# Second layer: causal product by running sums of K-V outer products, roots by a power on POOL, bias in PE's sum

### What is the reference?

```python
xn = layernorm(x)                                  # eps 1e-5
def proj(W): return (xn @ W).reshape(b, t, 16, 8).transpose(0, 2, 1, 3)
Q, K, V = feature(proj(Wq)), feature(proj(Wk)), proj(Wv)   # feature(x) = x + 1 if x > 0 else exp(x)
Z = 1.0 / (einsum('bhtd,bhtd->bht', Q, cumsum(K, axis=1)) + 1e-6)  # axis 1: the heads
unnorm = causal_dot_product(Q, K, V)               # out[t] = Q[t] @ sum_{s<=t} K[s]^T V[s]
attn = (unnorm * Z[..., None]).transpose(0, 2, 1, 3).reshape(b, t, 128) @ Wo + bo
ffn = (gelu(xn @ U1 @ V1 + b1) @ U2) @ V2 + b2     # rank 32, hidden 512
x = x + attn + ffn
```

### What was edited?

The product is now formed with the tokens on the partitions. For each tile POOL forms K times V for every head, 8 x 8 products, 1,024 columns in all; PE multiplies them with a triangular matrix of ones, so that each token's row holds the sums over the tokens up to it, and for the second tile of a sequence adds the sum of the first one by a matrix of ones; DVE multiplies the sums by Q out of PSUM (`read_out`) and adds up the eight products of each (`fold`). Q, K and V come from one matmul of 384 columns for each tile, with the columns of Wq and Wk put into another order by POOL. The denominator is a scan over the heads, a product and a sum, inverted in 64 columns. The attention's rows are turned by PE before the output projection. The variance's root is a power of -0.5 on POOL, and ACT scales and shifts x and y with it, in place of DVE. bo (with b2 of the feed-forward branch added to it early, as before) comes in by a matmul of one row into the output's sum. The addition of beta to x moves from POOL to DVE and to an earlier stage. POOL issues half of the gathers ahead of its first outer product and the rest between the later ones. The loops of this stage are unrolled.

```diff
@@ block.gpsimd @@
...
+            def roots(m, w):
+                pool.wait_ge(s_mv_ready, m)
+                chain.mark(pool.tensor_scalar(ve12[:, 0:w], mv12[:, 0:w, 1], 1e-5, None, ALU.add))
+                if m > 1:
+                    pool.wait_ge(s_n_ready, GT * m)
+                    pool.wait_ge(s_yn_ready, min(m, GROUPS - 2))
+                chain.wait()
+                chain.mark(pool.tensor_tensor(rstd12[:, 0:w], ve12[:, 0:w], minus_half[:, 0:w], ALU.pow))
+                chain.wait()
+                chain.mark(pool.tensor_tensor(nmr[:, 0:w], mv12[:, 0:w, 0], rstd12[:, 0:w], ALU.mult))
+                chain.wait()
+                pool.tensor_scalar(nmr[:, 0:w], nmr[:, 0:w], -1.0, None, ALU.mult).then_inc(s_norm_ready, 1)
+            def outer(n, q):
+                pool.wait_ge(s_f_ready, 2 * n + q // 2 + 1)
+                if n:
+                    pool.wait_ge(s_cum_done, GT * (n - 1) + (q | 1) + 1)
+                else:
+                    pool.wait_ge(s_xc_ready, GROUPS)
+                cols = slice(P * q, P * q + P)
+                shape = [P, DH, H, DH]
+                pool.tensor_tensor(KV[:, q, :].rearrange("p (d h e) -> p d h e", d=DH, h=H),
+                                   FE[n % 2][:, 1, cols].rearrange("p (d h a) -> p d h a", d=DH, a=1).broadcast_to(shape),
+                                   V[n % 2][:, cols].rearrange("p (a h e) -> p a h e", a=1, h=H).broadcast_to(shape), ALU.mult).then_inc(s_kv_ready, 1)
+            for t in range(TILES // 2):
+                gather(t)
+            outer(0, 0)
+            outer(0, 1)
+            roots(1, 3 * GT)
+            outer(0, 2)
+            base(2)
+            outer(0, 3)
+            for n in range(1, GROUPS):
+                m = n + 1
+                outer(n, 0)
+                outer(n, 1)
+                if m < GROUPS:
+                    roots(m, 2 * GT if m + 2 < GROUPS else GT)
+                if n <= 4:
+                    gather(TILES // 2 + GT * (n - 1))
+                    gather(TILES // 2 + GT * (n - 1) + 1)
+                outer(n, 2)
+                outer(n, 3)
+                if m + 1 < GROUPS:
+                    base(m + 1)
+                if n <= 4:
+                    gather(TILES // 2 + GT * (n - 1) + 2)
+                    gather(TILES // 2 + GT * (n - 1) + 3)
@@ block.tensor @@
...
-            def scores(g, p, q):
...
-            def values(g, p, q):
...
+            def projected(n, q):
+                i = 2 * GT * n + q
+                if i > 1:
+                    pe.wait_ge(s_a_free, i - 1)
+                mm(bank[q % 2][:, 0:3 * P], xnT[:, n % 2, P * q:P * q + P], wqkv[:, :], start=True, stop=True).then_inc(s_a_done, 1)
+            def low_rank(n):
+                mm(bank[7][:, :], u1_sb[:, :], xnT[:, n % 2, :], start=True, stop=True).then_inc(s_u_done, 1)
+            def hidden_rows(n, c):
+                i = 2 * GT * n + GT + c
+                pe.wait_ge(s_a_free, i - 1)
+                rows = slice(RANK * c, RANK * c + RANK)
+                mm(bank[c % 2][:, :], v1_sb[rows, :], PT[rows, :], start=True, stop=True).then_inc(s_a_done, 1)
+            def back_rank(n):
+                pe.wait_ge(s_pt_ready, n + 1)
+                pe.wait_ge(s_a_free, 2 * GT * n + 2 * GT)
+                for c in range(FC):
+                    last = mm(bank[7][RANK * c:RANK * c + RANK, :], u2_sb[:, c, :], Hf[:, c, :], start=True, stop=True,
+                              tile_position=(0, RANK * c))
+                last.then_inc(s_qf_done, 1)
+            def running(g, q):
+                pe.wait_ge(s_kv_ready, GT * g + q + 1)
+                if GT * g + q > 1:
+                    pe.wait_ge(s_prod_ready, GT * g + q - 1)
+                for w in range(2):
+                    cols = slice(512 * w, 512 * w + 512)
+                    last = mm(pair[q % 2][:, cols], causal[:, :], KV[:, q, cols], start=True, stop=q % 2 == 0)
                 if q % 2:
...
+                    for w in range(2):
+                        cols = slice(512 * w, 512 * w + 512)
+                        last = mm(pair[1][:, cols], ones_sq[:, :], KV[:, q - 1, cols], start=False, stop=True)
+                last.then_inc(s_cum_done, 1)
...
+            def combined(g):
+                pe.wait_ge(s_attnT_ready, g + 1)
+                pe.wait_ge(s_qf_ready, g + 1)
+                for q in range(GT):
+                    cols = slice(P * q, P * q + P)
+                    mm(bank[6][:, cols], ones_sq[0:1, :], bo_bc[0:1, :], start=True, stop=False)
+                    mm(bank[6][:, cols], QfT[g % 2][:, cols], v2_sb[:, :], start=False, stop=False)
+                    last = mm(bank[6][:, cols], attnT[:, cols], wo_sb[:, :], start=False, stop=True)
+                last.then_inc(s_y_done, 1)
+            for n in range(GROUPS + 1):
+                g = n - 1
+                if n < GROUPS:
+                    turned_rows(n)
+                    pe.wait_ge(s_n_T, n + 1)
+                    projected(n, 0)
+                    projected(n, 1)
+                if g > 0:
+                    attended(g - 1)
+                if g >= 0:
+                    running(g, 0)
+                if n < GROUPS:
+                    projected(n, 2)
+                    projected(n, 3)
+                if g > 0:
+                    combined(g - 1)
+                if g >= 0:
+                    running(g, 1)
+                if n < GROUPS:
+                    low_rank(n)
+                    pe.wait_ge(s_pt_ready, n + 1)
                     for c in range(FC):
...
+                        hidden_rows(n, c)
+                if g >= 0:
+                    running(g, 2)
+                if n < GROUPS:
+                    back_rank(n)
+                if g >= 0:
+                    running(g, 3)
+            attended(GROUPS - 1)
+            combined(GROUPS - 1)
@@ block.scalar @@
...
+            def evicted(n, q):
+                act.wait_ge(s_a_done, 2 * GT * n + q + 1)
+                if n:
+                    act.wait_ge(s_f_ready, 2 * (n - 1) + q // 2 + 1)
+                cols = slice(P * q, P * q + P)
+                qk = bank[q % 2][:, 0:2 * P].rearrange("p (f c) -> p f c", f=2)
+                nc.scalar.activation(EX[:, :, cols], qk, ACT.Exp)
+                nc.scalar.activation(RE[:, :, cols], qk, ACT.Relu)
+                copy(V[n % 2][:, cols], bank[q % 2][:, 2 * P:3 * P]).then_inc(s_a_free, 1)
+            def scaled(m, ahead):
+                act.wait_ge(s_norm_ready, m)
+                for q in range(GT):
+                    nc.scalar.activation(xn[:, m % 2, q, :], x_all[:, GT * m + q, :], ACT.Identity, scale=rstd12[:, q:q + 1],
+                                         bias=nmr[:, q:q + 1]).then_inc(s_n_ready, 1)
+                for g in ahead:
+                    at = GT * (1 + g - ahead[0])
+                    for q in range(GT):
+                        t = GT * g + q
+                        last = nc.scalar.activation(y_all[:, t, :], y_all[:, t, :], ACT.Identity, scale=rstd12[:, at + q:at + q + 1],
+                                                    bias=nmr[:, at + q:at + q + 1])
+                    last.then_inc(s_yn_ready, 1)
@@ block.vector @@
...
-            def masked(g, q):
...
+            def feature(n, i):
+                dve.wait_ge(s_a_free, 2 * GT * n + 2 * i + 2)
+                cols = slice(2 * P * i, 2 * P * i + 2 * P)
+                v.scalar_tensor_tensor(out=FE[n % 2][:, :, cols], in0=EX[:, :, cols], scalar=1.0, in1=RE[:, :, cols],
+                                       op0=ALU.min, op1=ALU.add).then_inc(s_f_ready, 1)
+            def read_out(g, q):
+                dve.wait_ge(s_cum_done, GT * g + q + 1)
+                dve.wait_ge(s_f_ready, 2 * g + 2)
+                v.tensor_tensor(prod[:, q, :].rearrange("p (c e) -> p c e", e=DH), pair[q % 2].rearrange("p (c e) -> p c e", e=DH),
+                                FE[g % 2][:, 0, P * q:P * q + P].rearrange("p (c a) -> p c a", a=1).broadcast_to([P, P, DH]),
+                                ALU.mult).then_inc(s_prod_ready, 1)
+            def fold(g, q):
+                dve.wait_ge(s_prod_ready, GT * g + q + 1)
+                v.tensor_reduce(unscaled[:, q, :], prod[:, q, :].rearrange("p (d c) -> p c d", d=DH), AXX, ALU.add).then_inc(s_fold_ready, 1)
+            def key_sums(g):
+                dve.wait_ge(s_f_ready, 2 * g + 2)
+                v.tensor_tensor_scan(cumK, scan_mask[:, :], FE[g % 2][:, 1, :], 0.0, ALU.mult, ALU.add).then_inc(s_cumk_ready, 1)
+            def weigh(g):
+                dve.wait_ge(s_cumk_ready, g + 1)
+                v.tensor_tensor(denprod, FE[g % 2][:, 0, :], cumK, ALU.mult).then_inc(s_denprod_ready, 1)
+            def denominator(g):
+                dve.wait_ge(s_denprod_ready, g + 1)
+                v.tensor_reduce(z[:, :, :], denprod.rearrange("p (q d h) -> p q h d", q=GT, d=DH), AXX, ALU.add).then_inc(s_den_ready, 1)
+            def guard(g):
```

(203 more changed lines are left out.)

330 lines of the change are left out of this document (70 added, 260 removed).

### What did one profiled run look like?

One profiled execution on the slowest core, in us unless ns is written; L12 is line 12 of the kernel. 1 busy time (PEld: TensorE's weight loads), 2 busy tenths in 40 slices (PEclk: granted clock), 3 DMA queues, 4 the chain that ended last, 5 costly groups with the idle time before them and its releaser, 6 DMA issues.

```text
span 594.7 us, 13553 instructions
## 1 busy us (share of the span) xinstructions
PE 505.0 (85%) x3828; PEld 390.9 (66%) x3829; DVE 412.3 (69%) x1350; ACT 272.0 (46%) x601; POOL 264.4 (44%) x313
## 2 busy tenths in 40 slices
PE   1899986565999999999955075899999999999996
PEld 2899983344899999999933032566565656566655
DVE  5988104200368888888863881989899999997573
ACT  0326753322666666666611082155353535354520
POOL 6110777775055555555555778562623030400000
PEclk9999987888999999999997589699999999999999
DMA  8998116994712222222251111110100000000000
GB/s 179 266 312 222 54 49 183 366 321 134 247 38 71 71 71 71 71 71 71 62 176 47 49 52 42 37 42 14 41 13 18 0 18 0 18 0 18 1 19 19
DMA packets 75281, 52.76 MB, mean 89 GB/s; under 512 B 10481, under 2 KB 71793, under 8 KB 75249
## 3 DMA queue, kind: packets, MB, share of 16 engines
q1 hardware_dynamic: 69088, 41.86, 24.2%
q0 software_dynamic: 4096, 8.40, 4.8%
q10 hardware_dynamic: 2064, 2.10, 1.1%
HBM read 35.37 MB, written 16.97 MB: 88 GB/s over the span
## 4 chain that ended last, share of the span: by engine, by line
PE 46%; DVE 19%; POOL 17%; issue 10%; DMA 6%; DVEq 1%; SPq 1%; POOLq 0%; ACT 0%; ACTq 0%
POOL slots_in L463 10%; PE bank L701 9%; PE bank L690 9%; PE bank L760 8%; POOL w_sb L512 5%; PE bank L747 5%; DMA xt<-slots_in 3%; DVE toep L1298 2%; DVE big L1333 2%; DVE stats L1020 2%; DVE mid L1298 2%; DVE x_all L1270 2%; DMA w_sb<-slots_out,pos 1%; PE bank L592 1%; PE bank L830 1%
## 5 line engine op out<-in xcount | busy, mean ns | idle before, releaser
L463 POOL DMA_INDIRECT slots_in<-xn_all,pos x64 | 63.4, 990 | 38.5 <-DVE pos L1162 19.4
L701 PEld LDWEIGHTS bank<-w_sb,mid 128*128 128x128 f32 x640 | 77.6, 192 | 2.0
L690 PE MATMUL bank<-xT,mid 128*128 128x256 f32 x320 | 77.7, 387 | 1.3 <-ACT mid L919 1.3
L701 PE MATMUL bank<-w_sb,mid 128*128 x640 | 77.7, 275 | 0.0
L512 POOL DMA_INDIRECT w_sb<-slots_out,pos x64 | 62.0, 969 | 23.7 <-issue 17.4
L928 ACT ACTIVATE mid<-bank,b_sb 128x256 f32<-128x256 f32 x160 | 62.9, 475 | 10.2 <-issue 8.5
L690 PEld LDWEIGHTS bank<-xT,mid 128*128 128x128 f32 x320 | 59.0, 195 | 8.2 <-issue 1.7
L484 POOL TENSOR_TENSOR mid<-mid,etab 128x256 f32<-128x256 f32 x40 | 31.6, 789 | 61.7 <-DVE mid L1243 58.3
L570 PE MATMUL bank<-big 128*128 128x128 f32 (+5 forms) x224 | 45.9, 288 | 12.9 <-POOL big L413 11.9
L1298 DVE TENSOR_TENSOR mid<-bank,causal 128x512 f32<-128x512 f32 x64 | 39.7, 682 | 9.0 <-PE bank L747 8.1
L571 PE MATMUL bank<-big 128*128 128x128 f32 (+2 forms) x224 | 44.7, 282 | 0.0
(11 more groups left out here) (208 smaller groups left out, 1081.8 us busy)
## 6 DMA issues: line engine op xcount, KB each, us to landing
big<-impulse_responses SPq DMA_DIRECT2D x4, 2048.0 KB, 11.2
toep<-impulse_responses SPq DMA_DIRECT2D x3, 2048.0 KB, 12.1
slots_in<-zero_sb SPq DMA_DIRECT2D x1, 5120.0 KB, 22.7
xt<-slots_in SPq DMA_DIRECT2D x40, 128.0 KB, 2.2
slots_out<-mid SPq DMA_DIRECT2D x40, 128.0 KB, 2.0
w_sb<-in_w SPq DMA_DIRECT2D x8, 512.0 KB, 8.7
x_all<-in_x SPq DMA_DIRECT2D x4, 512.0 KB, 6.8
toep<-impulse_responses ACTq DMA_DIRECT2D x1, 2048.0 KB, 8.6
```

The lines of the kernel that those rows point to most:

```text
L463: pool.indirect_dma_start(out=slots_in.ap(), out_offset=bass.IndirectOffsetOnAxis(ap=pos[:, k, t:t + 1], axis=0), in_=xn_all[:, t, :], in_ ...
L690: last = mm(bank[2 * p + c // 2][:, MW * (c % 2):MW * (c % 2) + MW], w1s[:, p, P * c:P * c + P], xT[:, p, :], start=True, stop=True)
L701: last = mm(bank[4 + p][:, P * q:P * q + P], hT[:, p, c, P * q:P * q + P], w2_sb[:, bass.ds(e, 1), c, :].rearrange("p a d -> p (a d)"), st ...
```

### How fast was the old version?

| | before |
|---|---|
| median of 3 runs | 596.16 us (595.95 to 597.1) |
| profiled execution, its own time / span | 596.4 / 594.7 us |
| PE busy, matmuls | 505.0 us (85%) |
| PEld busy, weight loads | 390.9 us (66%) |
| DVE busy | 412.3 us (69%) |
| ACT busy | 272.0 us (46%) |
| POOL busy | 264.4 us (44%) |
| mean granted TensorE clock, of full speed | 0.945 |

### What was predicted before the run?

PE was taken as the limit: 25.3 us of work plus 1.2 us of bubbles, 26.5 us a group; seven groups save 19 us, the first gives back about 2, making 579 us, range 562 to 600.

### What happened to the run time?

The edit cost 7.2% of the run time.

The kernel takes 638.51 us (median, 636.8 to 643.53) where the one before took 596.36: the ratio is 1.0717, 95% interval 1.0664 to 1.0769. It is slower by 42 us.

The account below looks back on a forecast made before the run.

Parts of the forecast that it names:

- Its loads: Second layer, per group: DVE about 20 us, PE 25.3, POOL 24.6 in the first four groups and 14.7 later.
- 25.3 us of PE work: PE, per group: running sums 11.7 us plus projections, transposes, low rank and output 13.6 us.
- 1.2 us of bubbles: PE, per group: idle time from evictions before the next projection, added to its work to give 26.5 us.
- the twelve of the running sums: PE, per group: twelve matmuls of 512 columns at 0.97 us each, 11.7 us.
- 14 other times 512 columns: PE, per group: projections, transposes, the low rank and the output, 13.6 us.
- the seven steps: Second layer: seven groups at 26.5 us each save 2.75 us apiece, 19 us.
- Relieved, as forecast: DVE, per group: about 20 us of work, so DVE is relieved and PE stays the limit.
- the 1.36 put down for a pass of 1,024 columns: DVE, per group: eight passes at twice 0.682 us or less, 10.9 us.
- The way named for a slower time: POOL's outer products run at half speed, 5.1 us each; POOL needs 35 us in four groups, kernel about 610; slower 0.24.
- the 2.55 forecast: POOL, first four groups: outer products priced by 1.27 us for 512 columns, four taking 10.2 us.
- The 2 us that the first group was to lose to the gathers: First group of the second layer: waits for 32 gathers ahead of its outer products, giving back about 2 us.

### Why was the prediction wrong?

The forecast was 579 us, 17 us faster; the measured time is 638.5, 42 us slower than 596.4. Its loads were about right, PE's in part by luck. What failed was the step from the loads to the time.

- **The main cause.** PE turns a group's attention rows ahead of the next group's first running sum (the triangular matmul of one tile). The rows are ready only after DVE has read out the last running sum, folded two tiles and scaled, 5.7 us in series (1.23, 3.68 and 0.79), and PE has only about 2 us of other work there. So PE stands still for 3.2 us in each step, and is then granted half of its clock, so that a running sum of 1.72 us takes 3.33. With the turn moved behind that sum and two projections, the output product and ACT's copy moved after it, and nothing taken out, the kernel took 599.2 us, 39 us less. That is nearly all of the 42 us, but not the whole miss: the forecast is another 20 us lower.
- **The bubbles, where the forecast failed.** It took 25.3 us of PE work and 1.2 us of bubbles for a step, 26.5 us. In a step of 33.95 us PE was busy for 28.5 and idle for 5.4 us, and four of its pieces ran in part or wholly at half clock: 3.71 us against 1.91, 3.33 against 1.72, 2.49 against 1.70 and 1.70 against 0.99 us, 4.9 us more. Idle time and clock explain 10.3 us; without them some 23.6 us are left, against the 25.3 forecast. The bubbles were taken from one engine's hand-overs (evictions before a projection), and the ring through DVE was not walked: last running sum, read-out, folds, scaling, turn, next running sum.
- **The clock, which the forecast left out.** It priced every matmul at the full clock that the second layer had before, where PE was busy for 28.4 of 29.3 us a step and granted 1.00. After the change the steps were granted 0.84 to 0.85. With three useless matmuls in the wait PE was granted 1.00 behind it and the kernel took 620.0 us, 18.5 us less, though work was added. The Trainium skill (TensorE: Matmul & The Clock Gate, section The HAM clock gate) has the engine's clock gated by its activity, with a lower state of 1.2 and an upper one of 2.4 GHz; the trace agrees, with 0.50 and 1.00 as the two ends of the granted clock in this stage. Behind the other waits, of 0.68 and 0.87 us around the hidden rows of the feed-forward branch, the clock fell in every step of the change, but with the bias taken out of PE's sum it stayed full there in two steps of six after the same waits. Why it falls there stays open.
- **PE's load.** Two errors have opposite signs. A matmul of 512 columns was put at 0.97 us and took 0.86 (two in 1.72), so the twelve of the running sums take 10.3 and not 11.7 us. And the forecast's 14 other times 512 columns hold the one-row bias matmul at the price of any of 128 columns, while it makes a tile of the output product 1.06 us long in place of 0.44, 2.5 us more a step.
- **The bias in PE's sum.** In the order of the change these 2.5 us lie on the ring. With the bias put back on POOL alone the kernel took 616.7 us, 21.8 us less. The two causes overlap: with the turn later as well it took 589.7 us, 48.8 us less and not 61, and there it was 0.8% below the kernel before.
- **The end.** The forecast took only the seven steps and let the end be. From the last group's low-rank product to the end it takes 61.8 us in place of 38.6. The causal product of the last group comes there with no projection of a next group beside it, PE was granted 0.50 from 600 to 610 us and from 630 us on, and an output product then takes 7.5 us in place of 4.2. With the turn later the end still took 54.6 us (543.98 to 598.6). That kernel was 7.0 us ahead of the one before at its second group and gained 5.1 us more in the six steps, and it lost 15.9 us in the end, which is why it was no faster. Part of the 15.9 may be a shift of the product within its step; the rest is the length of the pipeline and its clock, which no run here took apart.
- **DVE.** Relieved, as forecast: 21 to 22 us busy in a step against 20 forecast and 27 before. But the fold costs 1.91 us, not the 1.36 put down for a pass of 1,024 columns, and two folds lie in the ring. With one of them moved out the kernel took 626.9 us, 11.6 us less.
- **The way named for a slower time did not happen.** POOL's outer products took 1.97 us, less than the 2.55 forecast, and POOL waited 94 us for PE. The 2 us that the first group was to lose to the gathers do not show either: the stage reached its second group 5.0 us earlier than before, by the low-rank product.

### What carries over to other kernels?

When work moves to a new chain of engines, add up the chain of one step in program order, from one instruction to its next return, before adding up the loads of each engine; the step cannot be shorter than the longer of the two sums. Where an engine takes its work in program order, as PE did here, a consumer of another engine's late result belongs behind the independent work of the next step. A standstill on PE can have a second price, the clock behind it; three filler matmuls in the wait measured it here, 18.5 of 638.5 us. And count the end of the pipeline, where the last group's work stands alone, as a term of its own.

### What did the runs show that was not expected?

- A matmul with a single row of weights is not a cheap way to add a bias: it took 0.41 us and the full matmul behind it 0.42 in place of 0.22 us.
- A sum over eight elements that lie 128 columns apart took 1.91 us for 1,024 columns, the product of the same length out of PSUM 1.21 us; a sum of 512 with a stride of 16 took 1.01, products of 512 columns 0.69 us. The Trainium skill (VectorE: DVE Perf Modes, The perf-mode tier table) puts reductions and fp32 products in the same 1x mode, which would make them alike; here they were not, and no run tells whether the stride or the operation is the reason.
- The scan over 512 columns took 1.22 us, 1.8 times a product of the same length.
- A power on POOL took 1.04, 1.68 and 2.31 us for 4, 8 and 12 columns, some 0.16 us for each column; it lay on the chain of waits only once, ahead of the second group.
